# Layer norm and DCT folded into the query, key and value weights of a one-core audio tower

### Which function is being tuned?

```python
h = einsum('bfh,kh->bfk', frames, D)              # orthonormal DCT, 512 x 512
def _layernorm(x): (x - mean) / sqrt(var + eps)
# attention, per clip of 32 frames, 8 heads of 64 channels, input z = _layernorm(_layernorm(h)) * ln_g + ln_b
q_s, k_s, v_s = z @ wq + bq, z @ wk + bk, z @ wv + bv
q_p, k_p = z @ wqp + bqp, z @ wkp + bkp           # 96 columns each
logits = q_s k_s^T / 8 - |q_p - k_p|^2 * pscale
h = h + (softmax(logits) @ v_s) @ wo + bo
h = h + ffn(_layernorm(h))                        # one of 8 experts per row, 512 x 512 each, by channel 0
```

### What does the change do?

- The mean over the channels of h is taken from the samples: each row of samples is multiplied by the sum over channels of the DCT (`dsum`) and summed, and the mean times `dsum` is taken off (`centre`). ScalarE squares and sums the centred rows for the variance (`square`), GpSimd makes both scales, and the rows are scaled before they are folded.
- The weights of q, k, v and the points are multiplied at the start by the gain and by the DCT (`folded_weight`, 16 units of six products, each followed by a split); the shift goes into the biases. q, k and v are then products of the transposed frames themselves. z, its transposes, their splits, h in SBUF and h plus bias are gone.
- The DCT (`channels`) now opens the PSUM sum that the projection closes, scaled rows and all; `h1_tile` multiplies the bank by the row's deviation and adds the bias. The mean is stored beside h1 and subtracted from the expert's result. Softmax's scale takes the row's scale too.
- attend: where a head had one product of 128 keys and 128 queries, it has two of 64 keys and 64 queries, in two PSUM banks.
- Frames have their own transposed tiles for two blocks; probabilities, h1 and their statistics four instead of two tiles. The loading of experts begins later, three after the last q and k product, two more after its scores.

```diff
-CW = C + 2
+CW = C + 3
...
+        def attended(t):
+
+            return (tr_pair, sc_pair)[t % 2][:, :, 0:CC * P // 2].rearrange("p two (c q) -> p two c q", c=CC)
+
...
+            def fold_tile(a, t, first):
+
+                pool.wait_ge(scaled, T * a + t + 1)
+                if t >= 2 or not first:
+                    pool.wait_ge(frames_t, a * T + t - 1)
+                back = xc[:, t, HOP - 1:HALF - 1:-1]
+                pool.tensor_tensor(fold[:, t % 2, 0, :], xc[:, t, 0:HALF], back, ALU.add).then_inc(folded, 1)
+                pool.tensor_tensor(fold[:, t % 2, 1, :], xc[:, t, 0:HALF], back, ALU.subtract)\
+                    .then_inc(folded, 1)
+
+            def z_scale(a):
+
+                pool.wait_ge(squared, T * (a + 1))
+                pool.nop(nofuse=True)
+                pool.tensor_scalar(var_e[:, :], square_sum[:, :], (1.0 + EPS) / HOP, EPS * EPS, ALU.mult, ALU.add)\
+                    .then_inc(var_p, 1)
+                pool.wait_ge(var_p, a + 1)
+                pool.tensor_tensor(nxt_scale[:, RS, :], var_e[:, :], minus_half[:, :], ALU.pow).then_inc(scale_p, 1)
+                pool.wait_ge(scale_p, 2 * a + 1)
+                pool.tensor_tensor(nxt_scale[:, SD, :], nxt_scale[:, RS, :], var_e[:, :], ALU.mult).then_inc(scale_p, 1)
+
+            z_scale(0)
...
+            def square(a, t):
+                act.wait_ge(centred, T * a + t + 1)
+                if t == 0 and not first_block(a):
+                    act.wait_ge(frames_t, T * a)
+                    act.wait_ge(var_p, a)
+                if t >= 2:
+                    act.wait_ge(squared, T * a + t - 1)
+                act.activation(fold[:, t % 2, :, :].rearrange("p a n -> p (a n)"), xc[:, t, :], ACT.Square,
+                               accum_out=square_sum[:, t:t + 1]).then_inc(squared, 1)
...
+            def centre(a, first):
+
+                dve.wait_ge(x_loaded, XD * (a + 1))
+                if first:
+                    dve.wait_ge(dsum_in_s, 16)
+                else:
+                    dve.wait_ge(scale_put, a)
+                    dve.wait_ge(folded, 2 * T * a)
+                for t in range(T):
+                    dve.scalar_tensor_tensor(out=xc[:, t, :], in0=xs[:, t, :], scalar=-1.0 / HOP, in1=dsum[:, :],
+                                             op0=ALU.mult, op1=ALU.mult,
+                                             accum_out=nxt_scale[:, MEAN, t:t + 1]).then_inc(mean_d, 1)
+                for t in range(T):
+                    dve.wait_ge(mean_d, T * a + t + 1)
+                    dve.scalar_tensor_tensor(out=xc[:, t, :], in0=dsum[:, :], scalar=nxt_scale[:, MEAN, t:t + 1],
+                                             in1=xs[:, t, :], op0=ALU.mult, op1=ALU.add).then_inc(centred, 1)
+
+            def scale_rows(a):
+                dve.wait_ge(scale_p, 2 * a + 1)
+                dve.wait_ge(squared, T * (a + 1))
+                for t in range(T):
+                    dve.tensor_scalar(xc[:, t, :], xc[:, t, :], nxt_scale[:, RS, t:t + 1], None, ALU.mult)\
...
             def total(i, t):
-                k = t % 2
+
                 dve.wait_ge(exped, i * T + t + 1)
-                dve.tensor_reduce(sm[:, k, :], prob[:, k, :, :], XA, ALU.add).then_inc(summed, 1)
+                dve.tensor_reduce(sm[:, t, :], prob[:, t, :, :], XA, ALU.add).then_inc(summed, 1)
                 dve.wait_ge(summed, i * T + t + 1)
-                if t >= 2:
-                    dve.wait_ge(normed, i * T + t - 1)
-                dve.reciprocal(rc[:, k, :], sm[:, k, :]).then_inc(inverted, 1)
+                dve.reciprocal(rc[:, t, :], sm[:, t, :]).then_inc(recip, 1)
+                dve.wait_ge(recip, i * T + t + 1)
+                dve.tensor_scalar(rc[:, t, :], rc[:, t, :], scale[:, RS, t:t + 1], None, ALU.mult).then_inc(inverted, 1)
...
+                        dve.wait_ge(wo_low_s, 1)
+                else:
+                    dve.wait_ge(h1_stored[t], 16 * i)
+                    dve.wait_ge(y0_d, T * (i - 1) + t + 1)
+                row = h1[:, t, 0:C]
+                dve.scalar_tensor_tensor(out=row.rearrange(m_two, two=2), in0=out_bank[t][:, :].rearrange(two_m, two=2),
+                                         scalar=scale[:, SD, t:t + 1], in1=out_bias[:, :].rearrange(m_two, two=2),
+                                         op0=ALU.mult, op1=ALU.add).then_inc(h1_ready, 1)
                 dve.wait_ge(h1_ready, i * T + t + 1)
...
+                dve.scalar_tensor_tensor(out=res[:, k % 4, :], in0=ro[k % 2][:, :], scalar=g[:, k, C + 2:CW],
+                                         in1=g[:, k, 0:C], op0=ALU.subtract, op1=ALU.add).then_inc(res_ready, 1)
...
+            def folded_weight(u):
+
+                w, cc = u // CC, u % CC
+                pe.wait_ge(w_low, CC * (w + 1))
+                if w == 0:
+                    pe.wait_ge(dt_low, 1)
+                    high, low, bank = wp_h, wp_l, out_bank[u % 4][:, 0:256]
+                elif w < 3:
+                    pe.wait_ge(wf_low, u - 3)
+                    high, low, bank = w_h[:, w - 1, :, :], w_l[:, w - 1, :, :], out_bank[u % 4][:, :]
+                else:
+                    pe.wait_ge(wf_low, u - 1)
+                    high, low, bank = w_h[:, 0, :, :], wv_gl, ro[u % 2][:, :]
+                eo, rows = cc // 2, slice((cc % 2) * P, (cc % 2 + 1) * P)
+                product(bank, [((dt_h[:, eo, c, rows], dt_l[:, eo, c, rows]),
+                                (high[:, 2 * eo + c, :], low[:, 2 * eo + c, :])) for c in range(2)]).then_inc(wf_mm, 1)
+
...
-            def attend(i, t):
+            def attend(i, t, nxt):
                 pe.wait_ge(probs_t, i * T + t + 1)
                 pe.wait_ge(v_ev, i * T + t + 1)
                 if t >= 2:
                     pe.wait_ge(ot_low, i * T + t - 1)
-                for hd in range(HEADS):
-                    half = 64 * (hd % 2)
-                    last = pe.matmul(tr[t % 2][half:half + HD, (hd // 2) * P:(hd // 2 + 1) * P],
-                                     v[:, t, hd * HD:(hd + 1) * HD], prob_t[:, t % 2, hd, :],
-                                     start=True, stop=True)
+                elif t == 1:
+                    pe.wait_ge(shifted, T * (i + 1))
+                elif nxt:
+                    pe.wait_ge(xt_low, T * (i + 2))
+                pe.nop(nofuse=True)
+                for m in range(PAIRS):
+                    for two in range(2):
+                        keys = slice(64 * two, 64 * two + 64)
+                        for j in range(2):
+                            hd = 2 * m + j
+                            last = pe.matmul(attended(t)[HD * j:HD * (j + 1), two, m, :],
+                                             v[keys, t, hd * HD:(hd + 1) * HD], prob_t[keys, t, hd, :],
+                                             start=True, stop=True)
                 last.then_inc(pv_mm, 1)
 
-            def project(i, t):
+            def channels(i, b, t, first):
+
+                if t < 2:
+                    pe.wait_ge((q_ev, k_ev)[t], 2 * FEATURES * (i + 1))
+                else:
+                    pe.wait_ge(v_ev, i * T + t + 1)
+                if first and t == 0:
+                    pe.wait_ge(dct_low_s, 1)
+                cols = slice(t * P, (t + 1) * P)
+                for eo in range(2):
+                    accumulate(out_bank[t][:, eo * HALF:(eo + 1) * HALF],
+                               [((xt_h[b][:, 2 * eo + c, cols], xt_l[b][:, 2 * eo + c, cols]),
+                                 (dct_h[:, eo, c, :], dct_l[:, eo, c, :])) for c in range(2)], eo == 0, False)
+
+            def project(i, t, first):
                 pe.wait_ge(ot_low, i * T + t + 1)
-                if t >= 2:
...
+            def body(i, b, nxt, first, second):
 
                 n = 0
                 for s in range(FEATURES):
                     for side in range(2):
-                        features(i, s, side)
-                        if n == 1:
-                            if not first:
-                                rank(i - 1, second)
-                            if nxt:
-                                if first:
-                                    pe.wait_ge(xt_low, T)
-                                else:
-                                    pe.wait_ge(ot_low, T * i)
-                                transpose_frames(i + 1, 0)
-                        if nxt and n == 2:
-                            transpose_frames(i + 1, 1)
-                            if first:
-                                value_bias()
-                        if n == 3:
-                            if nxt and not first:
-                                pe.wait_ge(slot_b_d, i)
-                            if nxt and first:
-                                pe.wait_ge(h_ready, T)
-                            if nxt:
-                                dct(i + 1, 0)
-                        if nxt and n == 4:
-                            transpose_frames(i + 1, 2)
```

(217 more changed lines are left out.)

747 lines of the change are left out of this document (348 added, 399 removed).

### Where does the old version spend its time?

The page is one execution under the profiler, slowest core; times in us unless marked ns, Lnnn a source line. Parts: engine busy times, 40 slices in busy tenths (PEclk is TensorE's granted clock), DMA queues, the critical chain, the costliest instruction groups (busy, mean ns, idle before and its releaser), DMA issues. The chain is left out here.

```text
span 1419.9 us, 29879 instructions
## 1 busy us (share of the span) xinstructions
PE 1322.7 (93%) x11086; PEld 1073.2 (76%) x11087; DVE 753.9 (53%) x1600; ACT 546.6 (38%) x855; POOL 516.6 (36%) x653
## 2 busy tenths in 40 slices
PE   2779999999999999999999999999999909999997
PEld 2567778787878788888878787878787707888876
DVE  3527272736465564637373727374654646555554
ACT  2434444444444444343534344444444421111111
POOL 3323242415151515141423324151513144566654
PEclk9789999999999999999999999999999959999999
DMA  9130413132230404040403031322204343444443
GB/s 225 20 45 36 47 41 42 46 35 58 23 71 10 81 0 81 11 69 15 66 30 51 32 49 44 37 56 24 52 0 92 112 134 123 148 158 156 152 148 100
DMA packets 51821, 96.59 MB, mean 68 GB/s; under 512 B 13822, under 2 KB 14206, under 8 KB 51786
## 3 DMA queue, kind: packets, MB, share of 16 engines
q1 hardware_dynamic: 34146, 59.88, 21.4%
q0 software_dynamic: 13712, 35.82, 8.2%
q10 hardware_dynamic: 3928, 0.40, 0.3%
HBM read 49.14 MB, written 35.78 MB: 60 GB/s over the span
## 5 line engine op out<-in xcount | busy, mean ns | idle before, releaser
L1087 PE MATMUL qk_out<-z_t_high,wqk_high 128*128 128x512 f32 (+1 forms) x640 | 261.3, 408 | 6.6 <-DVE z_t_low L774 6.3
L1087 PE MATMUL qk_out<-z_t_high,wqk_low 128*128 128x512 f32 (+1 forms) x640 | 254.3, 397 | 0.0
L1087 PE MATMUL qk_out<-z_t_low,wqk_high 128*128 128x512 f32 (+1 forms) x640 | 253.4, 396 | 0.0
L1087 PE MATMUL row_out<-w_ffn_halves,z_t_high 128*128 x568 | 184.2, 405 | 4.6 <-DVE result L1044 1.6
L1087 PEld LDWEIGHTS qk_out<-z_t_high,wqk_high 128*128 128x128 f32 (+1 forms) x640 | 118.3, 185 | 38.1 <-DVE z_t_low L774 8.2
L1087 PEld LDWEIGHTS qk_out<-z_t_high,wqk_low 128*128 128x128 f32 (+1 forms) x640 | 117.7, 184 | 32.3
L1087 PEld LDWEIGHTS qk_out<-z_t_low,wqk_high 128*128 128x128 f32 (+1 forms) x640 | 118.6, 185 | 26.4 <-issue 0.2
L651 ACT ACTIVATE q_features<-qk_out,bias_scalar 64x512 f32<-64x512 f32 x128 | 87.5, 683 | 131.5 <-PE qk_out L1087 126.0
L756 DVE BATCH_NORM_STATS2 stat<-h 128x6 f32<-128x512 f32 x64 | 44.4, 694 | 174.9 <-ACT h L591 174.9
L498 POOL TENSOR_TENSOR prob<-prob,prob_scale 128x256 f32<-128x256 f32 x64 | 39.5, 616 | 258.6 <-DVE prob_scale L847 258.6
L858 DVE STREAM_TRANSPOSE prob_t<-prob 32x256 f32<-32x256 f32 x256 | 111.5, 436 | 27.7 <-POOL prob L498 24.5
(11 more groups left out here) (142 smaller groups left out, 2582.7 us busy)
## 6 DMA issues: line engine op xcount, KB each, us to landing
h_rows<-h SPq DMA_DIRECT2D x64, 257.0 KB, 2.9
samples<-in_x SPq DMA_DIRECT2D x64, 128.0 KB
w_ffn_halves<-in_L_ffn_W SPq DMA_DIRECT2D x8, 1024.0 KB, 7.7
samples<-in_x SPq DMA_DIRECT2D x64, 120.0 KB
q_features<-v SPq DMA_DIRECT2D x65, 96.0 KB
k_features<-v SPq DMA_DIRECT2D x65, 96.0 KB
gathered<-h_rows,index_now POOLq DMA_INDIRECT x71, 3.4
out<-result,index_now POOLq DMA_INDIRECT x71, 2.9
```

Of the source, the lines that this page charges most:

```text
L1087: last = pe.matmul(out_ap, w, m, start=n == 1, stop=n == 3 * len(pairs))
```

### How long did it take before?

| | |
|---|---|
| median of 3 runs | 1426.89 us |
| the profiled execution's own time | 1421.73 us |
| its span | 1419.9 us |
| PE busy | 1322.7 us (93%) |
| DVE, ACT, POOL busy | 753.9, 546.6, 516.6 us |
| granted TensorE clock, mean | 0.976 of full |
| chain that ended last: PE | 16% of the span |

### What was predicted before the run?

The prediction took TensorE to bound the kernel: 1427 us, less 26 for z transposes, less 14 for attend, plus 20 for the start and block 0, gives 1407 us, with 1385 to 1427 for 8 times in 10.

### What happened to the run time?

Slower: a run takes 6.4% more time than it did.

The change made the kernel slower: 1516.72 us median (1514.34 to 1522.09) against 1426.81 us (1426.38 to 1430.95) on the same chip, a ratio of 1.0639 with a 95% interval of 1.0615 to 1.0662. The profiled execution has a span of 1519.9 us, 100 us more than before.

The account below looks back on a forecast made before the run.

Parts of the forecast that it names:

- TensorE's work taken as the length of a block: From 107 to 940 us TensorE is busy 826.48 of 833 us, so its work in a block and the start count.
- the sixteen z transposes: Removed from each block on TensorE: about 1.7 us a block, 26 us with fifteen blocks after the first.
- attend: Twice as many passes of half the columns on TensorE: 0.8 us a tile saved, about 14 us, nothing to 30 possible.
- Short passes are not held up by their issue.: Step of the attend estimate: the scores' 256 passes of 32 columns take 2.67 us, 10 ns each.
- the chain of centring, squaring, scaling and folding: Across three engines before the first transpose: 2 us stall a block, 1451 us if attend gains nothing; slower overall: 0.11.
- The start: Weight preparation: first query product at 60 instead of 47.44 us, 7 us more in block 0, 20 us together.
- the 20 of the prediction: Net gain forecast for the whole kernel, in us: from 1427 to 1407 us.

### Why was the prediction wrong?

- **Main cause.** The time went up by 90 us (1426.8 to 1516.7 us) through two costs of nearly equal size, both in the order and the size of the programs and neither in the work. (1) TensorE's loop holds two blocks, 2678 matmuls and loads instead of 1244, and their code is fetched anew in each turn: between 300 and 1050 us 65 packets of code come in where the kernel before has none. The 256 short passes of the scores, 10 ns each, outrun the fetch and stop for about 2 us, once or twice a block. With a loop of one block the changed kernel took 1469.3 us, 47 us less; a loop of two blocks put into the kernel before, with nothing else, cost it 45 us. (2) The first exponents stand behind a value product's copy on ScalarE, and the split of attend behind all of softmax on VectorE, so TensorE waits 2.4 us before each block's first projection. With the exponents early the changed kernel took 1472.5 us, 44 us less. With both undone it took 1421.9 us, a ratio of 0.9965 to the kernel before. VectorE's order stayed as it was in all runs, so its own share in the second cost is read from the timeline and not shown by a run.
- **TensorE's work taken as the length of a block.** The prediction said that only what TensorE is asked to do in a block counts, and that this falls. The fall was about right in size, partly by luck. I foresaw 1.7 us for the sixteen z transposes and 0.9 us for attend, from 67.1 to about 64.5 us a block; with both costs undone the steady blocks take 64.7 to 64.8 us. Attend of a tile takes about 0.6 us instead of 1.03, so it gave some 1.6 us a block and not 0.9, and waits of 0.6 us for folded frames and up to 0.9 us for attend's split took the difference back. The step that failed was to take a sum of work as the length of a block because TensorE had been busy for 826 of 833 us. That share held for the old order and the old loop. The new one idles or runs slowly for more than it saves: blocks of 71.9 us on average.
- **"Short passes are not held up by their issue."** That step of the estimate for attend was read from 256 passes in 2.67 us, in a turn of the loop whose code was already there. It is true there. In code that is fetched while it runs the same passes took 7.3 us. The trace of before had the warning: its scores wait for issue, some 2 us each, in blocks 0, 1 and 2, whose code runs for the first time, and not once in the twelve turns of the loop after them. The change shows the doubled loop in plain sight, and my sum had no term for it.
- **The wrong chain as the risk.** I named the chain of centring, squaring, scaling and folding as the way to a slower kernel, with 2 us a block and 1451 us in all. It did arrive just late, but by 0.6 us a block, 13.2 us in all with the start and a wait of 2.5 us in block 0. The chain that mattered was the other one, softmax to projection. I did not lay its steps out. The first value product used to stand ahead of the scores and now stands behind them, so its copy, and with it the first exponent, comes later; and all four probability transposes now precede the first split, where two used to follow it.
- **No term for the clock.** The new waits of 2 us or more are often followed by half clock, in which products of 512 columns start 0.43 us apart instead of 0.23. Between 135 and 1140 us the records show 78.5 us of it after and none before; half of that time, up to 39 us by estimate, is lost work, nearly as much as either wait. The Trainium skill, "TensorE: Matmul & The Clock Gate", section "Part 1: The HAM clock gate", describes a gate with two rates, 1.2 and 2.4 GHz, set by how busy the array has been; the trace agrees: its granted clock is full or half and nothing else. In the run with the exponents early and in the run with the one-block loop half clock fell to 47.8 us, in the run with both to 17.1 us.
- **The start, and the end that had no term.** I estimated 20 us for weights that must be scaled and multiplied by the DCT first, 13 of them ahead of the first query product and 7 in block 0. The first query product came 19.7 us later (67.1 instead of 47.4 us) and block 0 took 6 us more, 25.5 us together; with both costs undone 21 us. The sum was nearly right, its split was not. The end had no term: from the start of the last block to the end of the program it takes 10 us more, with both costs undone too, where one stop of 5.5 us in the last block's scores is the largest part. In the profiled execution without both costs blocks 1 to 14 took 27 us less than before, the start and block 0 took 21 more and the end 10 more. That leaves nothing, and in the median of repeated runs 5 us are gained, not the 20 of the prediction.
- **What is not settled.** Spreading the scores among longer products cut the recorded waits for issue from 47.3 to 30.8 us and gained only about 10 us (a ratio of 1.0568 to the kernel before, where the changed kernel has 1.0639). How far ahead code is fetched, why the stops then grew to as much as 5.8 us, and why the last block of the kernel before ran its scores without a stop, no run here tells.

### What carries over to other kernels?

Count the matmuls and weight loads of one turn of TensorE's loop before unrolling it by two for the sake of a second buffer: here turns of 1244 to 1340 instructions were kept and turns of some 2,500 were not. The tell-tale is a wait for "issue" that stands at the same pass in every turn, with packets on the instruction queue while the loop runs. Where a second buffer is wanted, a copy on an idle engine can keep the code of all blocks the same (eight copies of 0.63 us a block on ScalarE, 47 us won). And when TensorE is 99% busy, write out each chain that now hangs on another engine's program order, softmax above all: a wait of 2.4 us a block, 38.6 us in all, cost 44 us, as the clock fell with it.

### What did the runs show of the hardware?

- A stretch of short passes needs its code in place: 256 passes of 32 columns take 2.44 to 2.67 us when no stop falls in, and 7.3 us with two stops of about 2 us. Long products (0.23 us apart for 512 columns) never waited for code in a steady block, except some 0.6 us at the jump back of the long loop.
- Products of 64 keys and 64 columns with 64 rows of the array each: 32 passes in about 0.5 to 0.6 us, where 16 passes of 128 keys and 128 columns took 1.03 us. The columns are 2048 in both. At the rate of the long products (512 columns in 0.227 us) 2048 columns one after another would take 0.91 us, so passes in different quadrants of the array overlap. The 16 passes before took turns in two column halves with all 128 rows (128*64 in their row) and show no overlap: 1.03 us. The Trainium skill, "TensorEngine Tiling (Array Packing)", section "Key Properties", says that different tiles can load weights and multiply in parallel; the trace agrees for the 64 x 64 tiles.
- One stop of 1.8 to 2.5 us in a block of some 71 us was enough to bring back half clock: 34.1 us of it, in 10 pieces within 14 blocks, in the kernel before with only the loop changed, where there had been none.
